# Latent projection of batches 3 to 7 as three passes over high and low parts, in a new step order

### Which function is being tuned?

```python
x = hidden_states                      # (8, 1024, 128)
a = layernorm(x)
latent = a @ W_basis.T                 # (8, 1024, 64)
v = a @ W_v.T + b_v
scores = (latent @ latent.T) / sqrt(64), causal
y = softmax(scores) @ v
x = x + layernorm(y @ W_o.T + b_o)
h = silu(lin(layernorm(x), w1)) * lin(layernorm(x), w2)   # 128 -> 512
h = gelu(lin(h, h1)); h = gelu(lin(h, h2))                # 512 -> 512, twice
x = x + layernorm(lin(h, w3))                             # 512 -> 128
```

### What does the change do?

For the batches 3 to 7 ScalarE's eviction of the transposed tokens rounds them to fp32r (`xt_hi1`), VectorE subtracts that from the bank in PSUM to make the low part (`lo_xt1`), and `latents` becomes three accumulated fp32r matmuls: high by high, low weights by high tokens, high weights by low tokens. The basis is split once. The order of calls changes on all four compute engines for the steps 1 to 6.

```diff
@@ GpSimd, each batch b
-                    copy_hm(b + 1, 0)
-                    copy_hm(b + 1, 1)
-                for k in w_at[b]:
-                    lo_weights(k)
-                for j in range(GT, NT):
-                    causal(b, j)
+                for k in w_at[b]:
+                    lo_weights(k)
+                if b + 1 < B:
+                    copy_hm(b + 1, 0)
+                causal(b, 4)
+                if b + 1 < B:
+                    copy_hm(b + 1, 1)
+                causal(b, 5)
+                causal(b, 6)
+                causal(b, 7)
@@ ScalarE
-                act.copy(xt[:, h * BANK:(h + 1) * BANK], ps_prep[:, h, :]).then_inc(xt_ready, 1)
+                act.copy((xt if b < PARTS else xt_hi1)[:, h * BANK:(h + 1) * BANK],
+                         ps_prep[:, h, :]).then_inc(xt_ready, 1)
...
+            act.wait_ge(basis_ready, 1)
+            act.copy(w_basis_hi[:], w_basis_x[:]).then_inc(w_basis_split, 1)
             for b in range(1, B):
                 round_lat(n, 0)
+                copy_o(b - 1, 2, ps_max[:, 0, :] if n < B else ps_prep[:, 0, :])
                 exp(b, 0)
                 exp(b, 1)
                 round_lat(n, 1)
-                copy_o(b - 1, 2, ps_max[:, 0, :] if n < B else ps_prep[:, 0, :])
-                copy_o(b - 1, 3, ps_max[:, 1, :] if n < B else ps_prep[:, 1, :])
                 exp(b, 2)
                 exp(b, 3)
+                copy_o(b - 1, 3, ps_max[:, 1, :] if n < B else ps_prep[:, 1, :])
...
@@ VectorE
+            def lo_xt1(b, h):
+                s = slice(h * BANK, (h + 1) * BANK)
+                v.wait_ge(xt_ready, HALVES * b + h + 1)
+                v.tensor_tensor(xt_lo1[:, s], ps_prep[:, h, :], xt_hi1[:, s].bitcast(F32),
+                                ALU.subtract).then_inc(xt_lo_ready, 1)
...
                 join_max(n)
+                if b + 2 < B:
+                    lo_xt1(b + 2, 0)
+                add_x1(b - 1)
+                if b + 2 < B:
+                    lo_xt1(b + 2, 1)
+                weigh_lo(b)
                 post_stats(b, range(0, 2))
-                weigh_lo(b)
-                add_x1(b - 1)
@@ TensorE
             def latents(b, h):
                 pe.wait_ge(xt_ready, HALVES * b + h + 1)
-                pe.matmul(ps_prep[:, h, :], w_basis_x[:], xt[:, h * BANK:(h + 1) * BANK],
-                          start=True, stop=True).then_inc(lat_done, 1)
+                s = slice(h * BANK, (h + 1) * BANK)
+                if b < PARTS:        # PARTS = 3
+                    pe.matmul(ps_prep[:, h, :], w_basis_x[:], xt[:, s], start=True, stop=True).then_inc(lat_done, 1)
+                    return
+                pe.wait_ge(w_basis_split, 2)
+                pe.wait_ge(xt_lo_ready, HALVES * (b - PARTS) + h + 1)
+                pe.matmul(ps_prep[:, h, :], w_basis_hi[:], xt_hi1[:, s], start=True, stop=False)
+                pe.matmul(ps_prep[:, h, :], w_basis_lo[:], xt_hi1[:, s], start=False, stop=False)
+                pe.matmul(ps_prep[:, h, :], w_basis_hi[:], xt_lo1[:, s], start=False, stop=True).then_inc(lat_done, 1)
@@ TensorE, step(b)
                 latents(n, 0)
-                latents(n, 1)
-                scores(b, 0)
-                scores(b, 1)
+                pe.wait_ge(max_ready, NMX * (b + 1))
                 project(b - 1, 2, ps_max[:, 0, :])
                 project(b - 1, 3, ps_max[:, 1, :])
+                scores(b, 0)
+                scores(b, 1)
+                latents(n, 1)
                 scores(b, 2)
                 scores(b, 3)
                 attend(b, 0)
                 attend(b, 1)
+                max_scores(n, 0)
                 scores(b, 4)
+                max_scores(n, 1)
                 attend(b, 2)
                 attend(b, 3)
-                max_scores(n, 0, 1)
                 scores(b, 5)
                 max_scores(n, 2)
...
                 scores(b, 11)
-                attend(b, 9)
                 transpose_x(b + 2, 0)
+                attend(b, 9)
                 attend(b, 10)
                 attend(b, 11)
```

More of the change, by code:

```diff
@@ L33, in layer_kernel @@
     assert C == P and 2 * R == P and HALVES == 2 and B % 2 == 0
+    PARTS = 3
     half_tiles = [range(NT // 2), range(NT // 2, NT)]
@@ L127, in layer_kernel @@
             neg = sb("neg", [P, P], F32R, one)
+            w_basis_hi = sb("w_basis_hi", [P, P], F32R, one)
+            w_basis_lo = sb("w_basis_lo", [P, P], F32R, one)
+            xt_hi1 = sb("xt_hi1", [P, T], F32R, one)
+            xt_lo1 = sb("xt_lo1", [P, T], F32R, one)
             max_junk = sb("max_junk", [P, 2, BANK], BF16, one)
@@ L203, in layer_kernel @@
         xt_ready = sem("xt_ready")
+        xt_lo_ready = sem("xt_lo_ready")
+        w_basis_split = sem("w_basis_split")
         lat_done = sem("lat_done")
@@ L637, in _ @@
                     round_lat(n, 1)
-                copy_o(b - 1, 2, ps_max[:, 0, :] if n < B else ps_prep[:, 0, :])
-                copy_o(b - 1, 3, ps_max[:, 1, :] if n < B else ps_prep[:, 1, :])
                 exp(b, 2)
                 exp(b, 3)
+                copy_o(b - 1, 3, ps_max[:, 1, :] if n < B else ps_prep[:, 1, :])
                 exp(b, 4)
+                exp(b, 5)
+                copy_yt(b, 0)
+                exp(b, 6)
                 for k in w_at[b]:
                     hi_weights(k)
-                copy_yt(b, 0)
-                exp(b, 5)
                 if b + 2 < B:
                     normalise(b + 2, range(0, 4))
+                if n < B:
+                    copy_o(b, 0, ps_prep[:, 0, :])
                 if n == B:
                     round_first_xt(0)
-                exp(b, 6)
                 if b + 2 < B:
                     normalise(b + 2, range(4, 6), last=False)
-                if n < B:
-                    copy_o(b, 0, ps_prep[:, 0, :])
                 exp(b, 7)
-                if n < B:
-                    copy_o(b, 1, ps_prep[:, 1, :])
                 if b + 2 < B:
@@ L662, in _ @@
                 exp(b, 9)
+                if n < B:
+                    copy_o(b, 1, ps_prep[:, 1, :])
                 exp(b, 10)
@@ L916, in prep_step @@
                 last = post_stats(b - 1, range(2, NG))
-                take_max(n, 0, 1)
+                take_max(n, 0)
+                take_max(n, 1)
                 if b + 2 < B:
                     ln1_scale(b + 2)
+                take_max(n, 2)
                 post_variance(b - 1, last)
-                take_max(n, 2, 3, 4, 5)
+                take_max(n, 3)
+                take_max(n, 4)
+                take_max(n, 5)
+                take_max(n, 6)
                 next_stats(b, 0)
-                take_max(n, 6, 7, 8)
+                take_max(n, 7)
+                take_max(n, 8)
                 ins = next_stats(b, 1)
-                take_max(n, 9, 10)
+                take_max(n, 9)
+                take_max(n, 10)
                 next_variance(b, ins)
@@ L1153, in _ @@
             ln1_variance(3, last)
+            v.wait_ge(basis_ready, 1)
+            v.wait_ge(w_basis_split, 1)
+            v.tensor_tensor(w_basis_lo[:], w_basis_x[:], w_basis_hi[:].bitcast(F32),
+                            ALU.subtract).then_inc(w_basis_split, 1)
             for b in range(1, B - 1):
@@ L1350, in step @@
                 latents(n, 0)
-                latents(n, 1)
+                pe.wait_ge(max_ready, NMX * (b + 1))
+                project(b - 1, 2, ps_max[:, 0, :])
+                project(b - 1, 3, ps_max[:, 1, :])
                 scores(b, 0)
                 scores(b, 1)
-                project(b - 1, 2, ps_max[:, 0, :])
-                project(b - 1, 3, ps_max[:, 1, :])
+                latents(n, 1)
                 scores(b, 2)
@@ L1359, in step @@
                 attend(b, 1)
+                max_scores(n, 0)
                 scores(b, 4)
+                max_scores(n, 1)
                 attend(b, 2)
                 attend(b, 3)
-                max_scores(n, 0, 1)
                 scores(b, 5)
                 max_scores(n, 2)
+                scores(b, 6)
+                max_scores(n, 3)
                 attend(b, 4)
-                max_scores(n, 3)
-                scores(b, 6)
                 max_scores(n, 4)
@@ L1372, in step @@
                 project(b, 0, ps_prep[:, 0, :])
+                max_scores(n, 6)
                 scores(b, 7)
-                max_scores(n, 6)
+                max_scores(n, 7)
                 attend(b, 6)
-                max_scores(n, 7)
+                max_scores(n, 8)
                 project(b, 1, ps_prep[:, 1, :])
-                max_scores(n, 8)
                 scores(b, 8)
+                max_scores(n, 9)
                 attend(b, 7)
-                max_scores(n, 9)
+                max_scores(n, 10)
                 scores(b, 9)
-                max_scores(n, 10)
                 attend(b, 8)
```

### What did one profiled run look like?

The page is one execution under the profiler, slowest core; times in us unless marked ns, Lnnn a source line. Parts: engine busy times, 40 slices in busy tenths (PEclk is TensorE's granted clock), DMA queues, the critical chain, the costliest instruction groups (busy, mean ns, idle before and its releaser), DMA issues.

```text
span 505.3 us, 7637 instructions
## 1 busy us (share of the span) xinstructions
PE 491.4 (97%) x2220; PEld 382.4 (76%) x2220; DVE 419.7 (83%) x1228; ACT 412.7 (82%) x730; POOL 143.2 (28%) x160
## 2 busy tenths in 40 slices
PE   7899999999999999999999999999999999999994
PEld 6567666766766678888888888888888888888893
DVE  6789999999977579769789797797897987976966
ACT  4878678678656698989989889899898898998973
POOL 5354274374373102001231222212312312121121
PEclk9899999999999999999999999999999999999997
DMA  5840000000000000120220211302302112022012
GB/s 169 277 133 1 2 0 2 1 2 1 2 0 1 1 2 21 41 65 21 84 90 34 83 55 60 93 21 83 103 22 83 63 62 83 30 74 63 21 42 65
DMA packets 37354, 25.95 MB, mean 51 GB/s; under 512 B 1825, under 2 KB 32466, under 8 KB 37330
## 3 DMA queue, kind: packets, MB, share of 16 engines
q1 hardware_dynamic: 37330, 25.66, 16.1%
HBM read 14.36 MB, written 11.27 MB: 51 GB/s over the span
## 4 chain that ended last, share of the span: by engine, by line
PE 89%; DVE 4%; ACT 3%; issue 1%; POOL 1%; DMA 1%; POOLq 0%; DVEq 0%; ACTq 0%
PE ps_h L1534 44%; PE ps_yt L1326 12%; PE ps_y L1534 5%; PE ps_u L1534 5%; PE ps_g L1534 4%; PE ps_max L1283 3%; PE ps_s L1308 3%; PE ps_s L1310 3%; PE ps_prep L1258 3%; PE ps_prep L1339 2%; PE ps_prep L1253 1%; PE ps_t L1534 1%; PE ps_max L1339 1%; DVE h_full L1006 1%; DMA x_sb<-x_dram 1%
## 5 line engine op out<-in xcount | busy, mean ns | idle before, releaser
L1534 PE MATMUL ps_h<-h_hi,w_hi 128*128 128x512 f32 (+1 forms) x520 | 198.3, 384 | 0.0
L1534 PE MATMUL ps_h<-h_lo,w_hi 128*128 128x512 f32 (+1 forms) x520 | 197.9, 383 | 0.0
L1534 PEld LDWEIGHTS ps_h<-h_hi,w_hi 128*128 128x128 f32 x520 | 97.7, 188 | 19.5
L1534 PEld LDWEIGHTS ps_h<-h_lo,w_hi 128*128 128x128 f32 x520 | 97.8, 188 | 19.3
L455 POOL TENSOR_TENSOR ln_rstd<-ln_var,minus_half 128x8 f32<-128x8 f32 (+2 forms) x20 | 28.2, 1409 | 179.8 <-DVE ln_var L282 179.8
L1326 PE MATMUL ps_yt<-probs,xa 128*128 128x512 f32 (+1 forms) x192 | 76.0, 500 | 0.0
L1006 DVE SCALAR_TENSOR_TENSOR h_full<-ps_u,scales,gate 128x512 f32<-128x512 f32 x64 | 46.4, 746 | 34.9 <-ACT gate L679 34.9
L553 ACT ACTIVATE probs<-ps_s 128x512 f32<-128x512 f32 (+1 forms) x96 | 45.2, 492 | 22.6 <-PE ps_s L1310 22.0
L690 ACT ACTIVATE h_full<-ps_h,scales 128x512 f32<-128x512 f32 x64 | 44.2, 690 | 22.1 <-PE ps_h L1534 11.0
L1017 DVE TENSOR_TENSOR h_lo<-h_full,h_hi 128x512 fp32r<-128x512 f32 x64 | 46.1, 737 | 16.8 <-ACT h_hi L695 16.7
L504 POOL TENSOR_TENSOR x_sb<-x_sb,y_ln 128x512 f32 (+1 forms) x13 | 33.6, 2586 | 79.9 <-DVE y_ln L1036 79.9
(11 more groups left out here) (146 smaller groups left out, 937.5 us busy)
## 6 DMA issues: line engine op xcount, KB each, us to landing
out_dram<-x_sb SPq DMA_DIRECT2D x15, 256.0 KB, 2.3
x_sb<-x_dram SPq DMA_DIRECT2D x7, 512.0 KB, 3.7
y_rows<-y_blocks SPq DMA_DIRECT2D x14, 256.0 KB, 2.0
y_tok<-y_rows SPq DMA_DIRECT2D x14, 256.0 KB, 2.8
x_rows<-x_blocks SPq DMA_DIRECT2D x13, 256.0 KB, 2.0
xt_raw<-x_rows SPq DMA_DIRECT2D x13, 256.0 KB, 3.1
w_raw<-w_mlp_t_dram SPq DMA_DIRECT2D x1, 2816.0 KB, 12.4
x_sb<-x_dram SPq DMA_DIRECT2D x2, 256.0 KB, 3.0
```

The costliest lines, as they stand in the source:

```text
L1534: ins = pe.matmul(bank, w[:, chunk, cols], h[:, k, :], start=(k == 0 and n == 0), stop=(k == len(weights) - 1 and n == len(passes) - 1))
```

### How fast was the old version?

| | |
|---|---|
| median of three runs | 506.07 us |
| the profiled execution, its own time | 507.06 us |
| its span in the profile | 505.3 us |
| TensorE (PE) busy | 491.4 us, 97% |
| VectorE (DVE) busy | 419.7 us, 83% |
| ScalarE (ACT) busy | 412.7 us, 82% |
| GpSimd (POOL) busy | 143.2 us, 28% |
| chain that ended last | PE 89%, DVE 4%, ACT 3% |

### Faster or slower?

The kernel now needs 1.3% more time.

The changed kernel takes 512.19 us (median of six runs, 510.58 to 514.18) against 505.96 us for the kernel before in the same runs (504.66 to 507.16): 1.0129 times as long, 95% interval 1.0107 to 1.0151, or 6.2 us slower.

The account below looks back on a forecast made before the run. The prediction took VectorE, instead of TensorE, to bound the attention steps: 3 to 4 us more in five steps, about 0.5 us back in step 6, about +3 us in sum, so 509.0 us, range 503.5 to 513.5 us.

Parts of the forecast that it names:

- The bound moves from TensorE to VectorE, and the kernel gets slower: Attention steps: VectorE's 18.0 us of work plus 1.4 us exceeds the 19.28 us step; about +3 us, chance of slower 0.52.
- TensorE gains 1.3 us a step: Attention steps: two latent products give back 0.6 us, and a 0.69 us wait for the second token eviction goes.
- Two subtractions cost 1.4 us a step: VectorE, steps 1 to 5, between one batch's last maximum and the next's first: two 512-column passes at 0.69 us, 1.4 us.
- About 0.6 to 0.8 us of 1.3 us of VectorE's idle time is taken up, so a step grows by 0.6 to 0.8 us: Attention steps: 19.4 us of VectorE work plus 0.5 to 0.7 us of remaining idle time gives 19.9 to 20.1 us.
- The last step gives back about 0.5 us: Step 6 of attention: it has no such token subtraction on VectorE and may give back about 0.5 us.
- the new order would remove waits: Attention steps: interleaved maxima remove nearly all VectorE waits, TensorE keeps 1.3 us six times, about 500 us; chance of faster 0.20.

### Why was the prediction right in its direction and half in its size?

The main cause: VectorE got two subtractions of 512 columns a step, 1.2 us in each of five steps, in the one stretch in which it sets the pace. With the low parts made for batch 3 alone and all else as in the change, the kernel took 507.31 us instead of 512.19 us (1.0032 times the kernel before instead of 1.0129), and the stretch from the last row maximum of a batch to the first of the next took 8.91 us instead of 10.09 us.

- **The bound moves from TensorE to VectorE, and the kernel gets slower: right.** Forecast 509.0 us (+3 us), measured 512.19 us (+6.2 us), twice the loss. VectorE's share of the chain that ended last went from 4% to 13%.
- **TensorE gains 1.3 us a step, 0.6 us by the passes and 0.69 us by a wait that goes away, if nothing else holds it: mis-sized, and of no use.** A product takes 0.76 us instead of the 0.87 us that an fp32 product takes when nothing holds it up, so the passes save about 0.2 us a step. The 0.69 us were idle time of the weight loads, while the matmuls ran on: the second product began 0.89 us after the first, which is 0.02 us more than a product takes. And a new wait came in, 0.31 us for the low parts at the first product. None of it could help: a kernel with the three passes and almost no subtractions has the same turn, 8.91 us, as one with fp32 products in the same order, 8.90 us. VectorE already set the length of this stretch. In the kernel before, the weight load for the third maximum waited 0.51 us for VectorE in the steps with two blocks of weights to reduce; with one block the two engines were within 0.2 us of each other.
- **Two subtractions cost 1.4 us a step: nearly right.** Their records are 0.69 us each, their spacing is 0.6 us, so 1.2 us.
- **About 0.6 to 0.8 us of 1.3 us of VectorE's idle time is taken up, so a step grows by 0.6 to 0.8 us: wrong, and the step that failed.** Steps grew from 19.12 to 20.16 us, by 1.04 us, and VectorE's idle time did not shrink: in a 20 us window it was busy 18.67 us before and 18.51 us after. I had added work and idle time over the whole step. The step is two stretches in a row, each with its own limit. From the last row maximum of a batch to the first of the next, VectorE works almost without gaps (at most 0.17 us in the kernel before) and sets the pace. From the first to the last maximum of a batch TensorE sets the pace: 9.83 us before, 9.79 us after, whatever VectorE had to do elsewhere. Its idle time lies in the second stretch and the subtractions in the first. The program lets TensorE run only two maxima ahead, through two PSUM banks, which is why the one should not pay for the other; no run had more banks. When the reduction over the low weights was moved from the first stretch to the second, the kernel took 509.06 us with the same work (1.0062 times the kernel before instead of 1.0129). In steps with one block of weights the first stretch shrank by 0.59 us and the second stayed at 9.78 us; in steps with two blocks the first shrank by 1.14 us and the second grew by 0.21 us, so there the moved work was more than its idle time could hold.
- **The last step gives back about 0.5 us: wrong.** From the last join of maxima in the steps to the MLP's first product it is 36.34 us (136.06 to 172.4 us) against 34.66 us (133.34 to 168.0 us), 1.7 us more. It holds the fifth pair of subtractions, 1.2 us; the rest, about 0.5 us, is a loss where a gain was forecast, and with the new order and fp32 products alone the same stretch was 0.6 us longer than before (132.90 to 168.15 us). The old order with three passes and subtractions took 35.8 us there (136.81 to 172.6 us), 0.6 us less than the change, so it is the order that costs here.
- **That the new order would remove waits: no gain to be measured.** Alone it took 506.09 us against 504.83 us, 1.001 times with an interval of 0.9989 to 1.003.

What the steps lost adds up: four steps at 1.04 us are 4.2 us, the stretch behind them is 1.7 us, and the step ahead of them was 0.3 us longer (38.05 to 56.87 us before, 36.26 to 55.42 us after), together 6.2 us. Forecast were 3 to 4 us for five steps less 0.5 us. The 0.3 us has another cause than the order or the subtractions: with the new order and fp32 products (37.81 to 56.95 us) and with the old order and three passes (36.44 to 55.55 us) that step was 0.3 us longer too, and in all three VectorE stands idle for 0.29 us just before the maxima are joined. What it waits for was not found.

The two profiled executions differ by 5.2 us in span and not by 6.2 us. That of the changed kernel came to the first join of maxima 1.8 us earlier and took 0.8 us more from the MLP's first product to the end. TensorE's granted clock goes with the first: in the kernel before it averaged 0.80 of the upper level of 2.4 GHz from 15 to 20 us and 0.86 from 20 to 25 us, and 1.00 in both windows of the changed kernel, an estimated 1.0 + 0.7 = 1.7 us. This varies between runs of one kernel: the mean clock of a whole execution lay between 0.990 and 0.998 for either. That the steps' 6.2 us equal the difference of the medians to a tenth is therefore in part chance. The 0.8 us at the end were not looked into.

Kernels with more than one such stretch are named in the Trainium skill, Perfetto Trace Analysis, section "Optimization Strategy": the most contended engine may change over time, and it may help to interleave the regimes. The trace agrees on the scale of half a step: VectorE set 9.09 us of it and TensorE the next 9.87 us. Moving the reduction from the one to the other goes that way.

### What carries over to other kernels?

When two engines hand work to each other through two buffers, cut the step where the buffers stop and start, and ask for each part which engine runs without gaps; add new work to that part's length, not to the engine's busy time in the whole step. Idle time in one part is no room for work in another, unless the work itself can be moved there, and then only as much as fits. And before an engine is relieved, look whether it already waits at the end of that part: then the relief is worth nothing.

### What did the runs show of the hardware?

The same kind of subtraction has two spacings on VectorE. The two subtractions of the tokens have successors 0.61 us after them (96.63 to 97.24 us, 99.33 to 99.94 us). Those of the latents, of the same 512 columns and the same length of record, start 0.71 us apart, and the last of them has its successor after 0.61 us again. VectorE's timeline of the changed kernel:

```profile
101.41 0.70 DVE L863 TENSOR_TENSOR lat_hl<-ps_prep,lat_hh 64x512 fp32r<-64x512 f32 x1
102.12 0.68 DVE L866 TENSOR_TENSOR lat_l<-ps_prep,lat_hh 64x512 fp32r<-64x512 f32 x1
...
103.54 0.68 DVE L866 TENSOR_TENSOR lat_l<-ps_prep,lat_hh 64x512 fp32r<-64x512 f32 x1
104.15 0.85 DVE L904 BATCH_NORM_STATS2 post_bn<-o_sb 128x6 f32<-128x128 f32 x4
```

They differ in that they alternate between partitions 64 to 127 (`lat_hl`) and 0 to 63 (`lat_l`), and they cover 64 partitions and not 128. The number of partitions is not what counts, as the `lat_l` at 103.54 us, of 64 partitions, is followed after 0.61 us by an instruction that starts at partition 0 like itself. According to the Trainium skill, VectorE: DVE Perf Modes, section "Two Vector instructions with no wait between them", an instruction whose operands start in another group of 32 partitions than those in front of it begins only when every earlier one has finished. The trace agrees with it, since the record of 0.70 us at 101.41 us ends before 102.12 us, while the one at 96.63 us, 0.69 us long, is overlapped by its successor at 97.24 us. No run here varied the partitions alone.
